# Attention joined with its projection and scored in 64-row tile pairs; sparse layers that add weighted rows by DMA

**Profile.** The page is one execution under the profiler, slowest core; times in us unless marked ns, Lnnn a source line. Parts: engine busy times, 40 slices in busy tenths (PEclk is TensorE's granted clock), DMA queues, the critical chain, the costliest instruction groups (busy, mean ns, idle before and its releaser), DMA issues. The chain is left out here.

```text
span 2574.2 us, 36290 instructions
## 1 busy us (share of the span) xinstructions
PE 2169.1 (84%) x12218; PEld 1293.4 (50%) x12219; DVE 1290.8 (50%) x2485; ACT 1078.4 (42%) x2195; POOL 645.0 (25%) x562
## 2 busy tenths in 40 slices
PE   5899999982867976999998599994958999676886
PEld 3333333351853541333334499993348999532554
DVE  5655555246136568888853300004660540355785
ACT  3424444430322631777775244442623444325111
POOL 1228888840421041000000122220002222120111
PEclk9999999995987986999999799997979999878898
DMA  2000000002640045234220766642047566300000
GB/s 67 5 1 9 14 14 14 22 26 81 207 128 1 1 152 66 34 46 56 35 34 26 263 202 202 200 145 88 1 165 265 196 197 201 121 11 1 1 1 33
DMA packets 141678, 214.34 MB, mean 83 GB/s; under 512 B 39648, under 2 KB 97692, under 8 KB 141548
## 3 DMA queue, kind: packets, MB, share of 16 engines
q1 hardware_dynamic: 131276, 186.10, 26.3%
q0 software_dynamic: 9696, 26.49, 2.7%
q10 hardware_dynamic: 576, 0.07, 0.0%
HBM read 182.00 MB, written 30.15 MB: 82 GB/s over the span
## 5 line engine op out<-in xcount | busy, mean ns | idle before, releaser
L2896 PE MATMUL experts_up_ps<-experts_rowT,experts_w 128*128 128x128 f32 x2864 | 340.4, 277 | 0.0
L2896 PEld LDWEIGHTS experts_up_ps<-experts_rowT,experts_w 128*128 128x128 f32 x2864 | 332.3, 194 | 0.2
L1828 ACT ACTIVATE heads_probs<-heads_score_ps 128x512 f32<-128x512 f32 x512 | 267.8, 602 | 141.7 <-PE heads_score_ps L1768 141.7
L1844 DVE TENSOR_REDUCE heads_part_max<-heads_shared_ps 128x2 f32<-128x1024 f32 x256 | 300.1, 1221 | 52.7 <-PE heads_shared_ps L1746 51.8
L3060 DVE TENSOR_TENSOR experts_y<-experts_down_ps,experts_b_now 128x256 f32<-128x256 f32 x78 | 33.1, 425 | 490.3 <-PE experts_down_ps L2906 490.1
L1331 POOL TENSOR_TENSOR core_xT<-core_xT,heads_probs 128x1024 f32<-128x1024 f32 (+1 forms) x112 | 264.1, 2358 | 24.7 <-ACT heads_probs L1504 11.0
L2964 ACT ACTIVATE experts_hT<-experts_up_ps,experts_b_now 128x128 f32<-128x128 f32 x624 | 208.6, 368 | 84.8 <-PE experts_up_ps L2896 66.5
L1543 DVE TENSOR_REDUCE heads_part_max<-heads_shared_ps 128x1 f32<-128x512 f32 x256 | 164.5, 686 | 146.5 <-PE heads_shared_ps L1373 146.3
L2845 POOL DMA_INDIRECT y_dram<-experts_y,experts_index x101 | 102.1, 1011 | 451.1 <-DVE experts_y L3060 407.3
L1504 ACT ACTIVATE heads_probs<-heads_score_ps 128x1024 f32<-128x1024 f32 x128 | 131.2, 1025 | 177.5 <-PE heads_score_ps L1400 176.2
L1768 PE MATMUL heads_score_ps<-heads_q,heads_k 66*128 66x512 f32 x512 | 187.8, 447 | 4.0 <-ACT heads_probs L1828 4.0
(11 more groups left out here) (564 smaller groups left out, 3228.4 us busy)
## 6 DMA issues: line engine op xcount, KB each, us to landing
experts_w<-in_L_ffn_W SPq DMA_DIRECT2D x39, 1024.0 KB, 4.6
experts_w<-in_L_ffn_w SPq DMA_DIRECT2D x39, 1024.0 KB
experts_w<-in_L_ffn_W SPq DMA_DIRECT2D x23, 512.0 KB
experts_w<-y_dram SPq DMA_DIRECT2D x20, 512.0 KB, 6.8
experts_b_now<-in_L_ffn_b SPq DMA_DIRECT2D x78, 128.0 KB
heads_q<-l_queries SPq DMA_DIRECT2D x32, 256.0 KB, 12.2
heads_k<-l_keys SPq DMA_DIRECT2D x32, 256.0 KB, 14.0
l1f_w<-in_L_ffn_W SPq DMA_DIRECT2D x8, 1024.0 KB, 10.7
```

The costliest lines, as they stand in the source:

```text
L1828: act.activation(probs[:, t % SLOTS_OF_PROBS, r, :], score_ps[:, i % RING, :], ACT.Exp, scale=SC).then_inc(exp_done, 1)
L1844: dve.tensor_reduce(part_max[:, g % 2, 2 * pair:2 * pair + 2, s, x], two, AX.X, ALU.max).then_inc(shared_read, 1)
L2896: done = pe.matmul(up_ps[:, f % 4, 0:SLOT], w1_sb[:, u, c, f * P:(f + 1) * P], rowT[:, u % 2, c, :], start=(c == 0), stop=(c == DC - 1))
```

**Old kernel.**

| what | us |
|---|---|
| median of three runs | 2579.84 |
| span of the profiled execution | 2574.2 |
| projection of the attention, first matmul to the stage's end | 918.0 to about 965 |
| peaks of the first group alone, before the first score | 965.4 to 1014.1 |
| attention loop, 128 steps | 1014.1 to 1381 |
| one-choice sparse layer: first and last scatter issued | 661.6, 741.4 |
| its tail: read back, weighting, statistics | 743.8 to 759.3 |
| tail of the last two-choice sparse layer | 2227.5 to 2250.2 |
| clock granted to TensorE, 985 to 1014 and in the loop | 0.50 and 1.00 of full speed |

**Computes.**

```python
# layer 1, first half, of the sparse layer "L1_ffn"
qkv = h @ w_qkv + b_qkv
scores = jnp.einsum('bqhd,bkhd->bhqk', q, k) / np.sqrt(DK)
attn = jax.nn.softmax(scores, axis=-1)
o = jnp.einsum('bhqk,bkhd->bqhd', attn, v).reshape(B, S, D)
x = x + o @ w_o + b_o
# second half, and likewise (with other weights and gates) in layers 0 and 2
topv, topi = jax.lax.top_k(logits, TOPK)
gw = jax.nn.softmax(topv, axis=-1)
ew = jnp.sum(jax.nn.one_hot(topi, E, dtype=h.dtype) * gw[..., None], axis=1)
hid = jax.nn.relu(jnp.einsum('td,edf->etf', h, W1) + b1[:, None, :])
out_e = jnp.einsum('etf,efd->etd', hid, W2) + b2[:, None, :]
moe = jnp.einsum('etd,te->td', out_e, ew)
return x + moe.reshape(B, S, D)
```

**Patch.** In the attention, projection and heads become one stage: the peaks of the first group are placed between the projection's matmuls, with a budget of one or two after each block. Queries and keys of 4 heads are laid out in two tiles of 64 partitions, so that a tile's matmul takes one head and the two tiles stand at different rows of TensorE. The negated maxima are added by a matmul of their own ahead of each score matmul. An exponential covers 1024 columns in place of 512; a peak's reduction covers 512 in place of 1024.

```diff
     work_at = {t: [] for t in range(-1, STEPS + 1)}
     for m in range(GROUPS * PEAKS):
-        g, s, x, pair = m // PEAKS, m % PEAKS // 4, m % 4 // 2, m % 2
-        work_at[-1 if m < AHEAD else (m - AHEAD) // 2].append((PEAK, g, s, x, pair))
+        g, s, x, i, tile = m // PEAKS, m % PEAKS // 8, m % 8 // 4, m % 4 // 2, m % 2
+        work_at[-1 if m < AHEAD else (m - AHEAD) // 4].append((PEAK, g, s, x, i, tile))
...
+
+    first = list(work_at[-1])
+    beside = {}
+    for j in range(FIRST_UNITS, UNITS):
+        beside[j], first = first[0:2], first[2:]
+    for t in range(NT):
+        n = 1 + t % 2
+        beside[UNITS + t], first = first[0:n], first[n:]
...
+                pool.tensor_tensor(low[:, j % 2, :], whole[:, j % WHOLES, :], high[:, j % 2, :].bitcast(F32),
+                                   ALU.subtract).then_inc(low_done, 1)
+
+            for j in range(UNITS):
+                if j == FIRST_UNITS:
+                    pool.memset(values[:, 0:H16, :, :], 0.0).then_inc(cleared, 1)
+                if j == 2 * FIRST_UNITS:
+                    pool.memset(values[:, H16:2 * H16, :, :], 0.0).then_inc(cleared, 1)
...
                 if item[0] == PEAK:
-                    _, g, s, x, pair = item
-                    b, c, odd = place(g)
-                    for i in range(2):
-                        r = 2 * pair + i
-                        rows = slice(32 * r, 32 * (r + 1))
-                        at = b * S + s * P
-                        done = pe.matmul(two[:, i, :], q_narrow[rows, c, at:at + P],
-                                         k_narrow[rows, odd, c, b * S + x * 512:b * S + (x + 1) * 512],
-                                         start=True, stop=True, tile_position=(32 * r, 0))
+                    _, g, s, x, i, tile = item
+                    b, c, y = place(g)
+                    rows = slice(SIDE * tile, SIDE * (tile + 1))
+                    at = b * S + s * P
...
-            def score(t, r):
+            def score(t, i):
                 g, half, c = t // PER, t % PER // BT, t % BT
                 u = g % 2
-                if t % PER == 0 and r == 0:
+                if t % PER == 0 and i == 0:
                     pe.wait_ge(loaded[u], 16 * LOADS * (g // 2 + 1))
-                    pe.wait_ge(max_loaded[u], 32 * (g // 2 + 1))
-                i = QUAD * t + r
-                if i >= RING:
-                    pe.wait_ge(exp_done, i - RING + 1)
-                pe.matmul(score_ps[:, i % RING, :], k[:, u, r, c * P:(c + 1) * P],
-                          q[:, u, r, half * 512:(half + 1) * 512], start=True, stop=True).then_inc(score_done, 1)
+                    pe.wait_ge(max_loaded[u], 16 * MAX_LOADS * (g // 2 + 1))
+                if t:
+                    pe.wait_ge(exp_done, 2 * (t - 1) + i + 1)
+                for tile in range(TILES):
+                    of = slice(SIDE * tile, SIDE * (tile + 1))
+                    pe.matmul(score_ps[:, i, tile, :], ones2[of, :], max_rows[of, u, i, half * 512:(half + 1) * 512],
+                              start=True, stop=False, tile_position=(SIDE * tile, 0))
+                for tile in range(TILES):
+                    of = slice(SIDE * tile, SIDE * (tile + 1))
+                    done = pe.matmul(score_ps[:, i, tile, :], k[of, u, i, c * P:(c + 1) * P],
+                                     q[of, u, i, half * 512:(half + 1) * 512], start=False, stop=True,
+                                     tile_position=(SIDE * tile, 0))
+                done.then_inc(score_done, 1)
...
+                return score_ps[:, j % 4 // 2, j % 2, :]
+
+            pe.wait_ge(loaded_w, 48)
+            for j in range(UNITS + NT):
+                if j >= 4:
+                    pe.wait_ge(bank_read, j - 3)
+                for r in range(DC):
+                    if j < UNITS:
+                        c, m = units[j]
+                        done = pe.matmul(bank_of(j), w[:, r, c * P:(c + 1) * P], core.xT[:, r, columns(m)],
+                                         start=(r == 0), stop=(r == DC - 1))
+                    else:
+                        t = j - UNITS
+                        done = pe.matmul(bank_of(j)[:, 0:D], core.xT[:, r, t * P:(t + 1) * P], w[:, r, 2 * D:3 * D],
+                                         start=(r == 0), stop=(r == DC - 1))
+                done.then_inc(product_done, 1)
+                if j == FIRST_UNITS:
+                    pe.wait_ge(narrow_vector, FIRST_UNITS)
+                    pe.wait_ge(narrow_scalar, FIRST_UNITS)
+                for item in beside.get(j, ()):
+                    share(item)
+            pe.wait_ge(narrow_vector, UNITS)
+            pe.wait_ge(narrow_scalar, UNITS)
...
+            pe.wait_ge(v_biased, NT)
             for t in range(STEPS):
-                items = work_at[t]
...
+                for i in range(2):
+                    for item in peaks[2 * i:2 * i + 2]:
+                        share(item)
+                        if early:
+                            keep_running(1)
+                    score(t, i)
+                for item in work_at[t]:
+                    if item[0] != PEAK:
+                        share(item)
                 if t == 1:
-                    pe.wait_ge(rested, BEFORE + EARLY * (QUAD + 1))
+                    pe.wait_ge(rested, BEFORE + EARLY * QUAD)
...
                 share(item)
 
...
+                act.wait_ge(low_out[u], 16 * UNITS // 2)
             for t in range(STEPS):
-                for r in range(QUAD):
-                    i = QUAD * t + r
-                    act.wait_ge(score_done, i + 1)
-                    if r == 0 and t >= SLOTS_OF_PROBS:
+                for i in range(2):
+                    act.wait_ge(score_done, 2 * t + i + 1)
+                    if i == 0 and t >= SLOTS_OF_PROBS:
                         act.wait_ge(value_done, t - SLOTS_OF_PROBS + 1)
-                    act.activation(probs[:, t % SLOTS_OF_PROBS, r, :], score_ps[:, i % RING, :], ACT.Exp,
+                    act.activation(probs[:, t % SLOTS_OF_PROBS, i, :, :], score_ps[:, i, :, :], ACT.Exp,
...
+            def split(j):
+                c, m = units[j]
+                u = j % 2
+                dve.wait_ge(bank_read, j + 1)
+                if j >= 2:
+                    dve.wait_ge(high_out[u], 16 * (j // 2))
+                    dve.wait_ge(low_done, j - 1)
+                dve.tensor_copy(high[:, u, :], whole[:, j % WHOLES, :]).then_inc(high_done, 1)
+                to, by = (q_narrow, side) if c < DC else (k_narrow, parity)
+                dve.tensor_scalar(to[:, 0, c % DC, columns(m)], whole[:, j % WHOLES, :], by[:, 0:1], None,
+                                  ALU.mult).then_inc(narrow_vector, 1)
+
             def take(item):
...
```

```diff
         def _(sp):
+            sp.wait_ge(weighed, 2)
             sp.dma_start(rows_dram.rearrange("(t p) d -> p t d", p=P), rows[:]).then_inc(rows_out, 16)
...
+            def after_first():
+                if pending is not None:
+                    sp.wait_ge(completed, NT // TILES)
+                sp.dma_start(sum_dram[0:T, :].rearrange("(t p) d -> p t d", p=P), core.x[:]).then_inc(based, 16)
+                if beside is not None:
+                    sp.wait_ge(rows_out, 16)
+                    sp.wait_ge(inverted, 1)
+                    beside.load(sp)
+
...
             sp.wait_ge(scattered[1], 16 * (SLOTS // 2))
             for x in range(NT // TILES):
-                for k in range(K):
-                    first = k * T + x * TILES * P
-                    sp.dma_start(back[:, x, k, :, :], y_dram[first:first + TILES * P, :].rearrange(
-                        "(t p) d -> p t d", p=P)).then_inc(returned[x][k], 16)
+                sp.dma_start(core.x[:, x * TILES:(x + 1) * TILES, :], sum_dram[x * TILES * P:(x + 1) * TILES * P, :].rearrange(
+                    "(t p) d -> p t d", p=P)).then_inc(returned[x], 16)
...
             def scatter(s):
                 if s == 0:
                     pool.wait_ge(indexed, 2)
+                    pool.wait_ge(based, 16)
                 pool.wait_ge(y_done, s + 1)
-                pool.indirect_dma_start(y_dram, bass.IndirectOffsetOnAxis(index[:, 1, s:s + 1], 0),
-                                        y_sb[:, s % 2, :], None).then_inc(scattered[s % 2], 16)
+                if s:
...
                 if not (isinstance(s, int) and s < 2):
                     dve.wait_ge(scattered[u % 2], 16 * (2 * i + u // 2))
+                dve.wait_ge(gathered[u], 16 * (i + 1))
+                gain_of = row_sb[:, u, D:D + 1]
+                if K == 2:
+                    dve.tensor_tensor(weight[:, u % 2, 0:1], row_sb[:, u, D:D + 1], by_choice[:, 0, bass.ds(s, 1)],
+                                      ALU.mult).then_inc(half_weight, 1)
+                    dve.tensor_tensor(weight[:, u % 2, 1:2], row_sb[:, u, D + 1:D + 2], by_choice[:, 1, bass.ds(s, 1)],
+                                      ALU.mult).then_inc(half_weight, 1)
```

(87 more changed lines are left out.)

414 lines of the change are left out of this document (196 added, 218 removed).

**After the run.** Run time went up by 1.0%.

The kernel after takes 2599.87 us (median of five runs, 2596.68 to 2601.66) against 2580.81 us for the kernel before beside it: a ratio of 1.0101, with a 95% interval of 1.0077 to 1.0124. The change makes the kernel about 1% slower.

The account below looks back on a forecast made before the run. The prediction took VectorE's four single reductions, 2.57 us a step, to bound the attention loop. Its terms, -27 -21 -31 +9 +3, summed to -67 us, giving 2513 us, with a range of 2465 to 2565 us.

Parts of the forecast that it names:

- The attention's loop: Attention loop: 108 steps at 2.7 us and 20 at 2.2, about 340 us, 27 us less, VectorE the bound.
- Ahead of the loop: Attention before its loop: 48 of 80 single peaks hide beside the projection; net 21 us less.
- The projection: Attention's projection, with peaks placed in it: grows by some 7 us on VectorE.
- the forecast 21: Attention, peaks not hidden beside the projection: 33 items x 0.64 us, 21 us remain ahead of the loop.
- The weighting at the tails: Sparse layers' tails: the weighting goes, 33.3 us busy, of which about 31 us should be won.
- Waiting in line: Sparse layers: each scatter waits for the one before, priced at 9 us more.
- the base copy: Sparse layers: the copy ahead of the first scatter, priced at 3 us more.
- a landing: One-choice layer: plain scatter done in 2.43 us, perhaps about 4 us with addition and weight loads, against 3.7 us a slot.
- Untouched stages: Stages outside the attention and sparse layers: the forecast's sum has no term for them.
- The strongest slower way in the prediction: Adding scatters of 9 us pace 101 slots, 64-row tiles don't overlap (some 120 us): about 2680 us; slower at all 0.08.

**Why the prediction was wrong.**

The prediction gave 2513 us, 67 us less; the kernel came out about 1% slower. Two causes hold the measured outcome, both of them lines of waits and not work. In the one-choice sparse layer (one expert for each token, 23 slots of 128 rows), each adding scatter waits for the landing of the one before, and the gather waits for the weighting: the layer takes 210.0 us in place of 186.8, and with that layer alone put back the kernel was as fast as before (2574.55 against 2574.8 us). In the attention, where most of the gain was expected, the fourth peak matmul of a step (a peak is a bfloat16 score made ahead for the row maxima) waits for one of three banks, with the second score and the values behind it: with that matmul put between the second score and the values, and nothing else changed, the attention took 479.0 us in place of 514.6, and the kernel as long as before (ratio 0.9982, 0.9962 to 1.0002). A smaller part, 7.4 us in a stage that the change doesn't touch, came with a lower granted clock, and its cause stays open.

**The attention's loop was forecast at 340 us, with VectorE as its bound; it took 383.6, against 366.5 before.** This is the step that failed most. The sizes were right: reductions of 0.62 us of busy time each, for which 0.64 was forecast, exponentials of 1.025 us, score matmuls of the two 64-row tiles side by side. The Trainium skill's page "TensorEngine Tiling (Array Packing)", section "Key Properties", says that different tiles can load weights and multiply in parallel; the trace agrees, with a pair of weight loads in 0.20 us, where a single one takes 0.196, and a pair of score matmuls in 0.40 us, where a single one takes 0.393. Missing was the ring of buffers in which the peaks lie until VectorE has reduced them: 2 of 1024 columns became 3 of 512 (one bank each), taken singly. So a step had a closed line: matmul to VectorE 0.42 us, first reduction and its release 0.75, then 1.77 us of second score and values until the next peak. That makes 2.94 us, the measured length of 73 of 106 steps, whatever the busy shares are. With the second score out of the line, 0.77 us less, it is about 2.2 us and VectorE does become the bound, with four reductions of 0.62 us in steps of 2.49 us. The loop then took 347.9 us: near the forecast's 340, which the kernel as written could not reach.

**Ahead of the loop 21 us were to be won; it was 8.6** (96.1 to 87.5 us from the first projection matmul to the first score). The projection grew from about 47 to 62 us and not by 7. I had priced the growth on VectorE, but by its busy time TensorE is the limit: it is busy for 58.41 of those 62 us, VectorE for 52.72. No run tests this. A block of two 512-column products took 1.72 us before and takes 2.24 with two peaks between; each peak, taken bank by bank, costs TensorE about 0.26 us, 48 of them 12.5 us. Then 26 us are left behind the projection, against the forecast 21; the granted clock was 0.61 there.

**The weighting at the tails was to give 31 us.** It gave 31.8: 5.8, 13.1 and 12.9 us from the first load back to the next norm. This step held.

**Waiting in line was to cost 9 us, and the base copy, x written to DRAM before the first scatter adds to it, 3.** In the one-choice layer the stretch from the first scatter to the first load back went from 82.2 to 110.1 us. The term's mechanism was right and its size was not: a landing was put at about 4 us, raised from the 2.43 us of a plain scatter at the idle end of the layer, where 4.55 us was measured in the middle, and 4.05 even without the addition. Not in the forecast at all was the gather, the load of a slot's rows, which stands behind the scatter in GpSimd's queue and waits for the weighting too. With the scatters split into two lines the layer took 196.8 us, with the gather's wait for the weighting taken out as well 189.0, with that wait taken out alone 212.1. About 5 us of the 28 were left with both out and were not separated. Up to its first scatter the layer took 1.1 us more than before, the base copy included. In the two-choice layers a slot takes about 7.2 us, more than a landing: there the stretch up to the first load back grew by 5.2 and 7.9 us, of which 1.3 and 3.1 stand ahead of the first scatter and 1.3 each behind the last. Which wait holds the rest was not tried; with the addition left out these layers took as long (355.0 and 355.4 us against 354.5 and 355.3). That leaves 7.9 and 5.0 us of gain. The Trainium skill's page "DMA: Bandwidth & Descriptors", section "Rules for kernel authors", says that an accumulating transfer reads its destination and writes it later, and that an earlier transfer's semaphore is to be waited for. No run here shows a lost addition; what they show is the price of that wait where a slot is shorter than a landing.

**Untouched stages were taken as constant.** Cross attention 2, the stage behind the first two-choice layer, took 7.4 us more. In 27 us of it the granted clock was 0.50 to 0.60, where it had been 0.81 to 1.00. It took 127.8 to 128.3 us in every run with the new two-choice layers but one (123.6, with the fourth peak between the second score and the values), and 119.2 with the old ones. What sets the clock back there was not tried; that the tail ahead of it is shorter is a guess.

The terms as measured: +17.1 and -8.6 in the attention, +1.3 in its remainder, +23.2, -7.9 and -5.0 in the sparse layers, +7.4 in cross attention 2 and -3.6 elsewhere, together +23.9 us. The strongest slower way in the prediction, an adding scatter of 9 us that paces all 101 slots and 64-row tiles that don't overlap, was not what happened either: the scatters' line set the pace only in the layer of 23 slots, and the tiles did overlap. Its 2680 us is also less than its own parts come to, as 5 us more on each of 23 slots (9 us in place of 4) and 120 us of TensorE's work alone make 2513 into about 2748.

**What to carry to other kernels.**

A bound by busy times holds only if the buffers between two engines cover the longest stretch of other work that the in-order queue puts between two of its uses. Follow one item round its ring, add latency, consumer and everything that stands behind it in the producer's queue, and compare this sum with the busy time; here one matmul's place was worth 35 us. Which order it is matters: with the fourth peak behind the values the same work still stood in the line and the step stayed at 2.95 us, and with it between the second score and the values the step fell to 2.49. Where a scatter has to wait for the one before, compare its landing under the loads of that very stage with the length of a slot, and look at what queues behind it on the same engine.

**What the runs showed of the hardware.**

A scatter of 128 rows of 1 KB that adds has an issue of 1.55 to 1.63 us on GpSimd, a plain one of 0.97 to 1.01 (one outlier in each trace: 2.10 and 1.73 us). The packets of the software queue doubled, from 9696 to 19392, for 0.4% more bytes (before: 26.49 MB):

```profile
q0 software_dynamic: 19392, 26.59, 6.5%
```

The Trainium skill's page "DMA: Bandwidth & Descriptors", section "SWDGE vs HWDGE vs iDMA", says that a GpSimd core computes each descriptor before an engine moves bytes; the longer issue with twice the packets agrees with that. Both come from the addition: with it left out, and all else as in the kernel after, the queue had 9696 packets for the same 26.59 MB and the issue took 0.99 us. By the runs, a chain of adding scatters goes at 4.5 to 4.6 us a link and one of plain scatters at 4.05 to 4.08 us, both beside weight loads; at the idle end of a layer a plain one was done 2.43 us after its issue began, and an adding one in 3.69 us (767.61 to 771.30).
